# Five units of a two-attention decoder layer are put at other steps of the loop body

## The edit

Only the list of units changes. `k2` goes from step 4 to step 1, `q2` from 11 to 9, `xT` from 9 to 10, `q3` from 13 to 11, `k3` from 15 to 13. By their places in the list the banks change with them: `k2` from bank 1 to 0 (so it follows `q0` there), `m3` from 0 to 1, `xT` from 1 to 0, `q2` and `q3` from 0 to 1, `qq` and `kk` from 1 to 0. `k3` stays in bank 1. From `v2` on nothing changes.

```diff
 UNITS = [
-    (0, "q0", -1), (1, "q1", -1), (3, "m3", -2), (4, "k2", -1), (8, "o2", -2), (9, "xT", 1), (11, "q2", -1),
-    (12, "qq", 1), (13, "q3", -1), (14, "kk", 1), (15, "k3", -1), (16, "v2", -1), (17, "xqT", -2), (19, "n1", 0),
+    (0, "q0", -1), (1, "q1", -1), (1, "k2", -1), (3, "m3", -2), (8, "o2", -2), (9, "q2", -1), (10, "xT", 1),
+    (11, "q3", -1), (12, "qq", 1), (13, "k3", -1), (14, "kk", 1), (16, "v2", -1), (17, "xqT", -2), (19, "n1", 0),
     (19, "vv", 1), (20, "v3", -1), (21, "ffn", -2), (21, "ctxT", 0), (23, "o1", 0), (24, "m0", -1), (24, "k0", 0),
     (25, "k1", 0), (27, "m1", -1), (27, "v0", 0), (28, "v1", 0), (29, "x1T", 0), (30, "m2", -1),
 ]
```

## The computation

```python
# self-attention, 16 heads of 16 channels, rotation by head index, causal
x = layernorm(x + attn1(x) @ W_proj + b_proj)
# cross-attention, 16 heads of 64 channels, causal, with a distance bias
q, k, v = x @ Wq + bq, ctx @ Wk + bk, ctx @ Wv + bv
w = softmax(q @ k.T / 8 + causal + slope[h] * (i - j))
x = layernorm(x + (w @ v) @ Wo + bo)
# matmul on rows rounded to int8
x = layernorm(x + quantised(x) @ weight_q.T * scales + bias)
```

## The kernel as it stood

| | before |
|---|---|
| time, median of 3 runs | 1153.6 us (1152.09 to 1154.85) |
| the profiled execution's own time | 1158.56 us |
| its span in the profile | 1156.8 us |
| one loop body (487 to 554 us, 554 to 621 us) | 67.00 us |
| TensorE (PE) matmuls busy in one loop body | 64.9 us |
| VectorE (DVE) / ScalarE (ACT) busy in it | 50.2 / 46.8 us |
| granted TensorE clock in it | 1.00 |
| one q or K product on PE (12 matmuls, 571.95 to 573.36 us) | 1.41 us |
| PE waits named in one loop body | 0.9 us for DVE neg_max L738; 1.1 us for DVE probsT L776, in 2 waits |

### Its profile

The page is one execution under the profiler, slowest core; times in us unless marked ns, Lnnn a source line. Parts: engine busy times, 40 slices in busy tenths (PEclk is TensorE's granted clock), DMA queues, the critical chain, the costliest instruction groups (busy, mean ns, idle before and its releaser), DMA issues.

```text
span 1156.8 us, 30267 instructions
## 1 busy us (share of the span) xinstructions
PE 1063.4 (92%) x8920; PEld 880.1 (76%) x8920; DVE 824.7 (71%) x3306; ACT 758.9 (66%) x2712; POOL 227.9 (20%) x294
## 2 busy tenths in 40 slices
PE   3478999999999999999999999999999999999984
PEld 3367788887878878787887878788787878787763
DVE  4545677787777768777776867777687777778484
ACT  3457667676766758676676767667676766767460
POOL 2020203031211303121130312113031211302111
PEclk9699999999999999999999999999999999999997
DMA  8761706033070603307070430707043070600000
GB/s 250 87 78 24 101 2 83 29 60 53 14 95 1 82 28 56 54 14 95 1 82 28 62 49 14 95 1 82 28 58 52 14 96 1 89 12 1 10 10 10
DMA packets 95444, 57.93 MB, mean 50 GB/s; under 512 B 5873, under 2 KB 94193, under 8 KB 95345
## 3 DMA queue, kind: packets, MB, share of 16 engines
q1 hardware_dynamic: 94912, 56.92, 32.8%
q10 hardware_dynamic: 432, 0.01, 0.0%
HBM read 40.13 MB, written 16.78 MB: 49 GB/s over the span
## 4 chain that ended last, share of the span: by engine, by line
PE 77%; DVE 9%; issue 7%; ACT 3%; DMA 1%; SPq 1%; DVEq 1%; POOL 0%; POOLq 0%; ACTq 0%
PE proj_bank L873 15%; PE out_bank L1039 12%; PE probsT_bank L1007 12%; PE proj_bank L881 10%; PE proj_bank L971 10%; PE score_bank L996 8%; DVE probsT L776 3%; PE proj_bank L888 3%; PE proj_bank L927 3%; PE score_bank L989 2%; DVE masked L738 2%; ACT probs L588 1%; PE proj_bank L865 1%; DMA k_st<-parts_dram 1%; DVE y2T L770 1%
## 5 line engine op out<-in xcount | busy, mean ns | idle before, releaser
L588 ACT ACTIVATE probs<-masked,neg_max 128x128 f32<-128x128 f32 (+1 forms) x1024 | 456.9, 451 | 277.6 <-DVE neg_max L738 277.2
L776 DVE COPY probsT<-probsT_bank 128x384 f32<-128x384 f32 x512 | 258.6, 547 | 34.2 <-PE probsT_bank L1007 34.0
L738 DVE CUSTOM_DVE_ANT_0 masked<-score_bank,alibi 128x128 f32<-128x128 f32 (+1 forms) x512 | 155.6, 354 | 111.5 <-PE score_bank L996 89.7
L738 DVE CUSTOM_DVE_ANT_0 masked<-score_bank,mask 128x128 f32<-128x128 f32 (+1 forms) x512 | 153.8, 353 | 105.2 <-PE score_bank L989 65.9
L1007 PE MATMUL probsT_bank<-ident,probs 128*128 128x128 f32 x1536 | 218.6, 278 | 5.0 <-ACT probs L588 3.8
L1007 PEld LDWEIGHTS probsT_bank<-ident,probs 128*128 128x128 f32 x1536 | 174.3, 141 | 33.5 <-issue 14.5
L588 ACT ACTIVATION_READ_ACCUMULATOR probs<-masked,neg_max 128x1 f32 x1024 | 197.3, 193 | 0.0
L1039 PE MATMUL out_bank<-probsT,v 128*32 128x256 f32 (+3 forms) x2048 | 148.6, 335 | 18.4 <-DVE probsT L776 18.2
L1039 PEld LDWEIGHTS out_bank<-probsT,v 128*32 128x32 f32 (+1 forms) x2048 | 95.6, 124 | 75.3 <-issue 34.7
L441 POOL COPY recip<-recip_h 128x512 f32<-128x512 f32 x80 | 49.0, 612 | 430.4 <-DVE recip_h L757 422.1
L971 PE MATMUL proj_bank<-wo_s,y2T 128*128 128x256 f32 x512 | 120.2, 379 | 0.7 <-ACT recip L536 0.7
(11 more groups left out here) (111 smaller groups left out, 1888.0 us busy)
## 6 DMA issues: line engine op xcount, KB each, us to landing
parts_dram<-parts SPq DMA_DIRECT2D x32, 384.0 KB, 3.3
q_st<-parts_dram SPq DMA_DIRECT2D x96, 128.0 KB, 5.7
k_st<-parts_dram SPq DMA_DIRECT2D x96, 128.0 KB, 9.6
x_in<-in_x SPq DMA_DIRECT2D x16, 256.0 KB, 2.8
c_in<-in_ctx SPq DMA_DIRECT2D x16, 256.0 KB, 2.9
out<-y_out SPq DMA_DIRECT2D x16, 256.0 KB, 2.2
k<-in_wk SPq DMA_DIRECT2D x1, 1024.0 KB, 9.4
v<-in_wv SPq DMA_DIRECT2D x1, 1024.0 KB, 11.4
```

Source lines behind the costliest of these rows:

```text
L588: done = nc.scalar.activation(probs[:, t % HEAD_SLOTS, lo:hi], masked[:, t % 2, lo:hi], ACT.Exp, bias=neg_max[:, t % 2, q:q + 1], scale=-1 ...
L738: done = nc.vector.tensor_tensor_reduce(out=masked[:, t % 2, lo:hi], in0=score_bank[t % 2][:, lo:hi], in1=(mask1 if kind == 1 else alibi[: ...
L776: nc.vector.tensor_copy(probsT[:, copy_slot(t)], probsT_bank[t % 2][:, 0:SC]).then_inc(turned_copied, 1)
```

## Timing with the edit

The kernel now needs 1.9% more time.

The changed kernel takes 1176.13 us (median of 4 runs, 1175.16 to 1177.29) against 1154.22 us (1152.09 to 1155.92) for the kernel before: a ratio of 1.0191, 95% interval 1.017 to 1.0212. It is slower by 22 us.

A forecast was written before the change was run, and what follows sets the result against it. PE was taken to bound the loop body, busy 64.9 of 67.0 us. Losses of 0.45 + 0.84 = 1.3 us a body, 15.6 us over 12 loop bodies, gave 1168 us, between 1150 and 1177 us.

The forecast's parts named there:

- both mechanisms: K product waiting for bank 0 behind q0, 0.45 us lost; q product moved ahead of step 12, 0.84 us lost.
- the sum: Loop body: 0.45 + 0.84 = 1.3 us lost a body, 15.6 us over 12 loop bodies.
- Step 1: Top of loop body: K product waits for bank 0 behind q0; PE idles about 2.1 us, loss about 0.45 us.
- Steps 9 to 18: q product fills 0.57 us; step 12 comes 0.84 us later, staying lost since VectorE and ScalarE's chain has no slack.
- the 0.57 us wait: At step 10, PE's wait for copied probabilities; the moved q product was to fill it.
- The written-out bodies: Unrolled bodies outside the loop: little loss, as the late mask need not occur there.
- only waits can change: Whole kernel: no work is added, so only waits can change; no size given.
- The strongest way to the other side: q0 freed early, later chain slack: up to 0.86 + 0.57 us won a body, 1136 us; faster by over 0.2%: 0.17.

## Afterwards

### Why the prediction came out right, and where it was short

The forecast was 1168 us, slower, between 1150 and 1177 us; 1176.13 us was measured, inside the range by 0.9 us. The direction and both mechanisms were right; the sum was 14 us where 22 us were lost, so it is in part luck that the range held.

**The main cause.** Two losses in a pass of the hardware loop, 1.5 us together (67.02 to 68.53 us). TensorE waits 2.11 us at step 1 for a PSUM bank (the accumulation memory that it writes) that ScalarE still holds. And a q product was placed ahead of a stretch of 14 us whose length the chain of VectorE and ScalarE sets, not TensorE's work. With the third K product alone moved the kernel took 1167.13 us, with the other moves alone 1167.36 us, each 1.2% over before.

**Step 1: the K product in bank 0, behind q0, was said to wait about 2.1 us and to cost 0.45 us a body.** The wait was 2.11 us (2.07 to 2.39 us over the passes), for ScalarE's reading of q0, and came at each of the 11 jumps back of the loop, not in its first pass. One move on ScalarE, q0 taken before the first exponential instead of after it, brought the changed kernel to 1152.87 us, the time of before (ratio 0.9974 to 1.0011). The price was mis-sized: 0.79 us a body with this move alone. Laid on the same start of VectorE's first mask, `times_v` of step 2 began at 623.57 us (563.56 us moved by the 60.01 us between the two masks) where before the same work was done by 622.9 us; the K product took 1.52 us from its start to the next scores, not 1.41 us, and the scores 0.43 us, not 0.3 us.

**Steps 9 to 18: the 0.57 us wait was to be won and 0.84 us lost, since a chain of VectorE and ScalarE from step 12 was read as without slack.** The wait went, the waits at steps 16 and 18 came (0.54 and 0.15 us), and with these moves alone a body is longer by 0.69 us. The chain is real: from the first mask of step 12 to `times_v` of step 18 it is 11.36 us before (573.98 to 585.34) and 11.31 us after (582.47 to 593.78). Before, TensorE was busy all through and just kept pace with it. From one step earlier, the turn of step 11, to `times_v` of step 18 it is 14.01 us before, 13.90 us after, 13.91 us with 10 of 12 matmuls of a K product in it left out, and 14.05 us with VectorE's row scales moved within it. That leaving out 1.17 us of TensorE's work changed nothing (1168.21 us against 1167.36 us, ratios to before of 1.0121 and 1.0122) shows that TensorE doesn't set the length; a profile with TensorE busy 92% of the time doesn't show that. Which of VectorE and ScalarE does is open: VectorE is busy 11.9 us of it and ScalarE 12.0 us, and VectorE waits 0.78 us for ScalarE's exponential at step 17. The loss then is the 1.41 us of the product now ahead of the stretch, less the 0.57 us won and less the 0.11 us by which the stretch is shorter: 0.73 us, near the 0.69 us measured.

**The sum: 1.3 us a body, 15.6 us over 12 bodies.** On 1153.6 us this comes to 1169 us, not 1168 us. Measured from one turn of the context to the next, 11 stretches of the loop grew by 1.51 us each in the median, 16.6 us. The written-out bodies were said to add little. There the K product doesn't wait at step 1, as the mask isn't late. The other four stretches between turns of the context, one of which has the loop's first pass in it, are longer by 0.3, 0.6, 0.9 and 0.7 us; ahead of the first turn it is 1.0 us more, a term that differs by up to 1.9 us between the kernels traced, and behind the last 1.6 us less. Together that is 18.4 of the 22 us.

**What was left out: the clock.** The forecast said that only waits can change. But in single bodies the granted clock fell to near half after TensorE had stood still. In the kernel with the K product alone moved it was 0.52 over the 3 us after a 2.1 us wait, and that body was 1.55 us longer than its neighbours, three times in one execution. The same happens before (0.62 after waits of 1.04 and 0.57 us; two bodies longer by 1.8 us) and once in the profiled execution of the changed kernel (0.50 after a wait of 2.11 us, a body longer by 1.6 us). In the profiles of before and after it therefore adds nothing to the loss. Whether it adds to the medians isn't shown, as only one execution of each kernel has a trace; the 3.5 us that are left stay open.

The strongest way to the other side named two conditions: that ScalarE frees q0 early enough for the K product to fill the stall, and that the later chain has slack. Taking q0 before the first exponential met the first and gave 23 us back. It didn't give a kernel faster than before, as the waits of steps 16 and 18 remained (0.58 and 0.16 us).

### What to carry to other kernels

Before moving work into an idle slot, ask what buffer it lands in and who empties it then: the slot here was idle because VectorE was late, and the same lateness held the bank that the work needed. Where a chain on other engines is as long as TensorE's work in a stretch, moving TensorE's work from inside it to ahead of it costs nearly its full length, less the waits that it fills there; leave out part of each engine's work in the stretch to see which one sets it, since busy shares don't say. Here that was done for TensorE only. And a unit's consumer may be worth moving with it: taking a finished product ahead of an exponential that had to wait anyway gave 23 us.

### What the runs showed of the hardware

VectorE starts the first mask of a pass 2.2 to 2.5 us late at each of the 11 jumps back of the hardware loop, with nothing that the profile names in the way. It doesn't do so between bodies that are written out, nor where the loop is entered. At that entry, ahead of the loop's first pass in the changed kernel, the same instructions stand like this:

```profile
215.79 0.68 DVE L770 TENSOR_TENSOR y2T<-out_bank,recip 128x512 f32<-128x512 f32 x1
216.39 0.28 DVE L738 CUSTOM_DVE_ANT_0 masked<-score_bank,mask 128x128 f32<-128x128 f32 x1
...
218.92 0.38 PE L873 MATMUL proj_bank<-cT_h,wk_h 128*128 128x256 f32 x1
```

There is no idle time before the mask, and PE's K product has no wait. The Trainium skill, in Advanced Engine Details and Errata (Control Flow Timing), puts a compare-and-branch at about 108 ns; the 2.18 us seen here at the loop's turn are some twenty times that, so the branch alone isn't what takes the time, and no run here isolates what does.

VectorE also has an instruction that takes far longer than its work. The 128x2 operation of L712 takes 1.10 us in the changed kernel; with the row scales moved one step it takes 0.17 us, and then the operation of L729 takes 1.27 us, where it took 0.43 us. Beside each of the lengthened operations GpSimd (POOL) runs an operation on two inputs. In the changed kernel:

```profile
585.79 1.16 POOL L450 TENSOR_TENSOR qk<-qk,parts 128x512 f32<-128x512 f32 x1 [3.90 <-ACT parts L559]
585.88 1.10 DVE L712 TENSOR_SCALAR x_scale<-amax 128x2 f32<-128x2 f32 x1
```

With the row scales moved:

```profile
522.22 0.17 DVE L712 TENSOR_SCALAR x_scale<-amax 128x2 f32<-128x2 f32 x1
...
524.23 1.31 POOL L457 TENSOR_TENSOR parts<-qk,parts 128x512 bf16<-128x512 f32 x1 [3.16 <-ACT parts L599]
524.55 1.27 DVE L729 TENSOR_SCALAR xq<-y_out 128x512 bf16<-128x512 f32 x1
```

L712 ends at 586.98 and GpSimd's operation at 586.95; in the changed kernel all 13 that are lengthened (0.94 to 1.11 us) end within 0.03 us of it, and the 3 that have no such operation beside them take 0.17 us. L729 ends 0.28 us after GpSimd's operation. So these two VectorE operations last until GpSimd's is done. It puts 0.9 us of holding into the stretch of steps 11 to 18, and moving the row scales changed which operation is held. No run moved GpSimd's operation away.

The clock fell after short waits, 2.1 us in one case and 1.04 and 0.57 us in another, and in most bodies with the same waits it didn't. The level reached, 0.52, and the matmuls starting 0.21 us apart instead of 0.12 us are the lower of the two levels, 1.2 and 2.4 GHz, that the Trainium skill names in TensorE: Matmul & The Clock Gate (Part 1: The HAM clock gate); by the levels alone the trace agrees.
